# Making one operand of the out-projection's second token group on GpSimd instead of spilling and reloading it

### Which function is being tuned?

```python
xn = layernorm(x)                       # x: 8 sequences of 2048 tokens x 2048
# attention-like branch on xn
h  = layernorm(xn) * ln1_w + ln1_b
u  = h @ in_w + in_b                    # 2048 x 2048
y  = ssm_heads(u, A, Bm, Cm, Dm)        # 16 heads of 128: h = A h + B u, y = C h + D u
x1 = xn + y @ out_w + out_b             # the out-projection: 2048 x 2048
m  = layernorm(x1) * ln2_w + ln2_b
a  = x1 + gelu(m @ w1 + b1) @ w2 + b2   # hidden 8192
# expert branch on xn: 8 experts of rank 128, the top 2 of them weighted
f  = sum_e combine[:, e] * (xn @ Wa[e] @ Wb[e])
out = x + a + f
```

### What does the change do?

T4 of the second token group is no longer made by VectorE in the heads. It is neither spilled nor reloaded. GpSimd makes it, in eight subtractions of 128x512, in its program between the `out_w` loads of unit 9 and unit 10: all wait for the reloaded T2, the first four besides for the first product of unit 7, the last four for its fifth. The spill shrinks from three blocks of 8 x 128x512 to two.

```diff
@@ ssm_order: steps of the heads
     for k in range(7):
         put(12 * (k + 9), 0.0, "ta", 1, k)
-        put(12 * (k + 9), 0.0, "tb", 1, k)
@@ build_program
-    d_tsp = nc.dram_tensor("t_spill", [128, 3, 8, SEG], BF16).ap()
+    d_tsp = nc.dram_tensor("t_spill", [128, 2, 8, SEG], BF16).ap()
@@ sync
         def spill_t(k):
 
-            e.wait_ge(s["v_ot"], V_OT[("tb", 1, k)][1])
-            src = (pool3[:, 0:768].bitcast(BF16) if k == 7 else pool1[:, 14336:15872])
-            e.dma_start(out=d_tsp[:, :, k], in_=src.rearrange("p (a b) -> p a b", a=3)
+            e.wait_ge(s["v_ot"], V_OT[("ta", 1, k)][1])
+            src = (pool3[:, 0:512].bitcast(BF16) if k == 7 else pool1[:, 14336:15360])
+            e.dma_start(out=d_tsp[:, :, k], in_=src.rearrange("p (a b) -> p a b", a=2)
                         ).then_inc(s["tsp"], 16)
...
-        for sem, done, n, k, ks, at in (("tl0", 1, 1, 4, 4, 4 * D), ("tsp", 2, 0, 0, 8, 8 * D),
-                                        ("tl1", 1, 2, 0, 4, 0), ("tl1", 5, 2, 4, 4, 4 * D + SEG)):
+        for sem, done, n, k, ks, at in (("tl0", 1, 1, 4, 4, 4 * D), ("tsp", 2, 0, 0, 8, 8 * D)):
             e.wait_ge(s["p_o"], 49 + done)
@@ gpsimd
         for v in range(NT):
+            if v == 10:
+                e.wait_ge(s["tl0"], 32)
+                for k in range(8):
+                    if k in (0, 4):
+                        e.wait_ge(s["p_o"], 49 + (1, 5)[k // 4])
+                    e.tensor_tensor(O_(1, "T4", k), O_(1, "B21", k), O_(1, "T2", k), ALU.subtract
+                                    ).then_inc(s["g_t4"], 1)
@@ tensor: unit v, product j
                 elif v == 8 and j == 4:
-                    e.wait_ge(s["v_ot"], V_OT[("tb", 1, 7)][1])
+                    e.wait_ge(s["v_ot"], V_OT[("ta", 1, 7)][1])
                 elif v == 8 and j == 6:
-                    e.wait_ge(s["tl1"], 32)
+                    e.wait_ge(s["g_t4"], 8)
@@ vector: unit 0
             if v == 0:
                 operand_sums("ta", 1, 7)
-                operand_sums("tb", 1, 7)
```

More of the change, by code:

```diff
@@ L38 @@
 ) + tuple(f"hx{i}" for i in range(16)) + tuple(f"ho{i}" for i in range(16)) + (
-    "g_ident",
+    "g_ident", "g_t4",
     "v_const", "v_st", "v_nb", "v_tr", "v_rt", "v_lg", "v_comb",
@@ L260, in t_counts @@
     for st in [x for x in ssm if x[0] in ("ta", "tb")] + [
-            ("ta", 0, 7), ("tb", 0, 7), ("ta", 1, 7), ("tb", 1, 7)]:
+            ("ta", 0, 7), ("tb", 0, 7), ("ta", 1, 7)]:
         out[st] = (n, n + (3 if st[0] == "ta" else 1))
@@ L578, in T1_ @@
     def T1_(name, k):
-        if name in ("T1", "T2", "T4"):
-            return staged(("T1", "T2", "T4").index(name), k)
+        if name in ("T1", "T2"):
+            return staged(("T1", "T2").index(name), k)
         return O_(1, name, k)
@@ L798, in sync @@
                     spread(n + 4)
-            elif st[:2] == ("tb", 1):
+            elif st[:2] == ("ta", 1):
                 spill_t(st[2])
```

### What does the profiler show before the change?

One profiled execution on the slowest core, in us unless ns is written; L12 is line 12 of the kernel. 1 busy time (PEld: TensorE's weight loads), 2 busy tenths in 40 slices (PEclk: granted clock), 3 DMA queues, 4 the chain that ended last, 5 costly groups with the idle time before them and its releaser, 6 DMA issues.

```text
span 2393.0 us, 35479 instructions; the slowest of 8 cores (2380.6 to 2393.0 us)
## 1 busy us (share of the span) xinstructions
PE 2331.6 (97%) x11855; PEld 1098.7 (46%) x12088; DVE 1408.5 (59%) x2356; ACT 557.8 (23%) x806; POOL 207.0 (9%) x360
## 2 busy tenths in 40 slices
PE   5999999999999999999999999999999999999999
PEld 3545545444444444444444444444444444444444
DVE  5512364579889755545655654675665555565566
ACT  4624433211214231032023013003103202301300
POOL 0000001000000001101101101100011011011000
PEclk9999999999999999999999999999999999999999
DMA  8703225464635655555555454789864554554588
GB/s 207 171 10 52 32 38 102 91 144 84 144 98 136 138 88 88 88 89 88 88 89 87 85 88 86 162 170 186 185 131 85 87 86 85 87 86 87 89 187 217
DMA packets 126894, 259.90 MB, mean 109 GB/s; under 512 B 13305, under 2 KB 61945, under 8 KB 124162
## 3 DMA queue, kind: packets, MB, share of 16 engines
q0 software_dynamic: 63776, 170.98, 42.7%
q1 hardware_dynamic: 62946, 86.64, 12.2%
HBM read 395.99 MB, written 32.54 MB: 179 GB/s over the span
## 4 chain that ended last, share of the span: by engine, by line
PE 93%; DMA 4%; issue 1%; DVE 1%; ACT 0%; another core or an unknown queue 0%; DVEq 0%; POOL 0%; SPq 0%; POOLq 0%; ACTq 0%
PE pt_a L1412 50%; PE pt_b L1412 14%; PE pt_a L1280 6%; PE pt_b L1208 4%; PE pt_b L1191 4%; PE pt_a L1054 4%; PE pt_a L1309 2%; PE pt_b L1309 2%; PE pt_b L1280 2%; DMA pool<-in_w_p 1%; DMA pool<-x 1%; PE pt_a L1177 1%; DMA bufB<-t_spill 1%; DMA pool<-w_p 1%; PE pt_b L1339 1%
## 5 line engine op out<-in xcount | busy, mean ns | idle before, releaser
L1853 DVE TENSOR_TENSOR bufA<-pt_a,bufA 128x512 bf16<-128x512 f32 (+1 forms) x480 | 331.7, 691 | 439.2 <-PE pt_a L1412 422.9
L1412 PE MATMUL pt_a<-bufB,pool 128*128 128x512 bf16 x2202 | 503.8, 379 | 2.4
L1412 PE MATMUL pt_a<-pool 128*128 128x512 bf16 x1505 | 344.6, 379 | 1.7 <-DVE bufA L1853 0.2
L1412 PEld LDWEIGHTS pt_a<-bufB,pool 128*128 128x128 bf16 x2248 | 219.5, 98 | 262.8 <-issue 0.5
L2058 ACT ACTIVATE bufA<-pt_a 128x512 f32<-128x512 f32 x160 | 95.6, 597 | 819.8 <-PE pt_a L1412 817.3
L1412 PE MATMUL pt_a<-bufB,bufA 128*128 128x512 bf16 x1058 | 244.0, 379 | 1.2
L1412 PEld LDWEIGHTS pt_a<-pool 128*128 128x128 bf16 x1536 | 149.4, 98 | 177.7 <-issue 0.7
L2061 ACT ACTIVATE pool<-bufA,b_c 128x512 bf16<-128x512 f32 x192 | 138.5, 722 | 310.7 <-DVE bufA L1853 310.7
L1853 DVE TENSOR_TENSOR bufA<-pt_b,bufA 128x512 bf16<-128x512 f32 (+1 forms) x160 | 110.7, 692 | 149.1 <-PE pt_b L1412 146.5
L1412 PE MATMUL pt_a<-pool,bufA 128*128 128x512 bf16 x750 | 172.5, 379 | 0.9
L978 POOL DMA_DIRECT2D pool<-w_p x168 | 89.7, 538 | 930.4 <-PE pt_a L1412 903.2
(11 more groups left out here) (210 smaller groups left out, 2515.5 us busy)
## 6 DMA issues: line engine op xcount, KB each, us to landing
pool<-w_p POOLq DMA_DIRECT2D x172, 512.0 KB, 7.1
bufA<-w_p POOLq DMA_DIRECT2D x84, 512.0 KB, 7.2
pool<-x SPq DMA_DIRECT2D x16, 1024.0 KB, 10.2
pool<-out_w_p POOLq DMA_DIRECT2D x32, 512.0 KB, 7.4
pool<-in_w_p POOLq DMA_DIRECT2D x16, 512.0 KB, 9.3
bufA<-x SPq DMA_DIRECT2D x32, 256.0 KB, 5.6
out<-bufA SPq DMA_DIRECT2D x32, 256.0 KB, 4.7
bufB<-x SPq DMA_DIRECT2D x32, 256.0 KB, 11.5
```

Source lines behind the costliest of these rows:

```text
L1412: i = e.matmul(bank(u, x), wblk(u, b)[:, k * 128:(k + 1) * 128], X_(name, k) if up else H_(name, k), start=(k == 0 and j in (0, 1, 3)), st ...
L1853: e.tensor_tensor(out, bank(u, x), other, ALU.add).then_inc(s["v_rd"], 1)
```

### How long did it take before?

| quantity | value |
|---|---|
| time, median of 3 runs | 2518.98 us (2393.86 to 2837.61) |
| profiled execution, its time | 2394.56 us |
| its span, slowest core | 2393.0 us (cores 2380.6 to 2393.0) |
| mean granted clock of the cores | 0.997 to 0.999 |
| TensorE matmul busy | 2331.6 us, 97% |
| VectorE busy | 1408.5 us, 59% |
| ScalarE busy | 557.8 us, 23% |
| GpSimd busy | 207.0 us, 9% (360 instructions) |
| chain that ended last | TensorE 93%, DMA 4%, issue 1%, VectorE 1% |
| out-projection (matmuls of line 1280) | starts 507.5 to 710.0 us |

### What did the forecast say?

The prediction took TensorE, 97% busy, to bound the kernel; saved waits of 2.4 to 2.9 us of 2394.6, with nothing counted for VectorE, gave 2392 us. Range 2382 to 2530 us, within 2%: 0.95.

### What happened to the run time?

About level: a run takes 0.28% more time than it did.

The change made the kernel slightly slower: against the kernel before, 1.0028 with a 95% interval of 1.0018 to 1.0037, about 6.7 us of 2394. Over all ten executions each, the medians are 2400.69 us (2399.06 to 2737.06) and, for the kernel before, 2447.16 us (2391.93 to 2837.61); in some executions of either kernel the cores of one die ran at a lower clock, so every time and ratio from here on is of the others alone: 2400.34 against 2393.47 us. The profiled execution took 2400.59 us, its slowest core 2399.1 us (cores 2387.3 to 2399.1).

A forecast was written before the change was run, and what follows sets the result against it.

The forecast's parts named there:

- TensorE waits 2.4 us for the T4 reload, and that goes: At unit 8's seventh product: the 2.4 us wait for T4's reloaded second half goes, and part of a 0.5 us wait.
- T2 is there at about 602 us: Before GpSimd's subtractions: the T2 reload, issued first at 595 us, lands at about 602 us, an estimate.
- An operation takes at most 1.15 us, eight make 9 us: GpSimd's subtractions: a 128x128 operation took 0.287 us, so a 128x512 one at most 4 x 0.287 = 1.15 us.
- T4 is ready near 611 us, and the load behind it: T4 is ready near 611 us, before its use at 616.4; unit 10's out_w load moves from 605.9 to near 611.
- the margin of 3 us: Unit 10's out_w load needs some 8 us, lands at about 619 us; VectorE first reads it at 622.5 us.
- The sum is -2.4 to -2.9 us: Whole kernel: the 2.4 us wait and part of the 0.5 us saved, of 2394.6 us, about 0.1%.
- GpSimd over 2 us an operation, the load near 628 us, VectorE stalls, 2400 us: Rival in unit 9: VectorE's bf16 work slows GpSimd, T4 comes at 618 to 620 us; 6 us net, no chance given.
- VectorE's loss in the heads is worth nothing: In the heads VectorE loses eight operations of 0.42 us, 3.4 us; TensorE hardly waits for it there, so nothing counted.

### Why was the prediction wrong?

**The main cause.** The change made the kernel 6.7 us slower (ratio 1.0028), above all because GpSimd works in order and the load of unit 10's out_w stood behind T4, which came late. The load was issued at 618.86 us instead of 605.94, VectorE stood 5.88 us at its first read of those weights, ahead of additions that TensorE needed, and TensorE stood 5.93 us. With no subtractions at all (T4 left unmade) the kernel took 2388.04 us; with this load alone held back, a microsecond further than in the changed kernel, it took 2397.27 us. With the subtractions kept and the load ahead of them (and the start chosen so that the engines alternate), it took 2395.10 against 2400.34 us, so the place of the load is worth 4 to 5 us of the loss. The rest, and the reason why no saving was left even then, is that GpSimd and VectorE slow each other.

**Point by point**, the prediction's steps shortened.

- "TensorE waits 2.4 us for the T4 reload, and that goes": right. With the reload gone and no subtractions in its place the kernel took 2388.04 us, 0.9978 of before. That is 5.3 us, more than the 2.4 to 2.9 us counted, since TensorE ran below full clock after the wait (granted clock 0.81 in 618 to 627 us before, 1.00 without the wait); 24 matmuls took 7.0 us there in place of 5.34. Waits of 2.9 us and 1.7 us of clock make 4.6 of the 5.3 us. That share of the clock was left out of the sum.
- "T2 is there at about 602 us": it landed at 605.5 us, 11.5 us after its issue. In the slowest core's trace of the kernel before the same reload had landed 12.3 us after its issue, which already spoke against 602. GpSimd started at 605.69 us, 3.7 us behind the estimate.
- "An operation takes at most 1.15 us, eight make 9 us": right for GpSimd undisturbed (8.91 us for eight where VectorE was shut out), and wrong where it shares with VectorE, as here: 1.50 and 1.86 us, 13.2 us from the first to the last, 4.2 us more than counted. That the undisturbed figure came out is partly luck, for it was four times that of another operation with one input. The Trainium skill, GPSIMD Engine Reference, section "Elementwise — side-by-side cycle accounting", has some 2.6 cycles an element for two inputs at 1.2 GHz, which by estimate is 1.11 us for 512 elements; the undisturbed 1.15 us agree.
- "T4 is ready near 611 us, and the load behind it": this is the step that failed. Late T2 and slow operations together made it 618.86 us, 7.9 us later. The load then needed 10.5 us to land and not 8, which is another 2.4 us. VectorE came to read at 623.5 us, the load was there at 629.3: the margin of 3 us was used up three times over. The test: when the first four subtractions no longer waited for the half of T2 that they don't read, T4 was done at 611.4 us, the load went out at 611.30 us, and the kernel took 2392.24 us, ratio 0.9998. A load at the predicted moment did no harm.
- "The sum is -2.4 to -2.9 us": this failed too, even with the load on time. In that same run T4 and the load came at the predicted moments, and the kernel was level with the one before in place of 2.4 us faster, and 4.2 us above the kernel without subtractions. The prediction put at nothing what GpSimd's arithmetic does to VectorE. TensorE waited 4.3 us for a slowed VectorE in that run, and 1.81 us in unit 8 of the changed kernel.
- "GpSimd over 2 us an operation, the load near 628 us, VectorE stalls, 2400 us": the prediction named the way it went and the time, as the strongest way to the other side, and gave it no chance of its own. It took operations of only 1.5 to 1.9 us, because the late T2 did the rest; the load landed at 629.3 us. The error lies in weighing two estimates, each of which stood on the friendly side, against a margin of 3 us.
- "VectorE's loss in the heads is worth nothing": the profiles bear it out. In the kernel before, four cores did not wait for the T4 reload, and made T4 on VectorE in the heads; they took 2380.6 to 2385.5 us. The eight cores of the kernel without subtractions, spared that work, took 2380.5 to 2385.3 us.

**What fell on the way.** Putting the load ahead alone looked like the cure and was at most a small one: 2398.89 us. There GpSimd's eight subtractions shut VectorE out on seven cores, one operation of it took 8.57 us, and TensorE waited 7.95 us. Eight idle subtractions added to the kernel before did the same (2399.12 us, ratio 1.0042). So the arithmetic is a real second cost, of a size that hangs on the moment; in the changed kernel itself, where the engines alternate, it is directly the smaller part of TensorE's new waits (1.81 of 9.58 us), but slow operations made 4.2 us of T4's lateness too. Why one start leads to the block and another to alternating stays open.

### What carries over to other kernels?

Work given to an idle engine stands in that engine's program: ask what it issues next, when its reader needs that, and take the latest, not the likely, landing of what the work waits for. Give each piece of such work only the wait for what it reads. Price elementwise work on GpSimd beside a busy VectorE at one and a half times its undisturbed time, and expect VectorE's operations with two SBUF inputs to be held; a few hundred nanoseconds in the start decided here between 2395.1 and 2398.9 us.

### What did the runs show of the hardware?

- A 128x512 bf16 subtraction on GpSimd took 1.15 us with VectorE shut out and 1.5 to 1.86 us when they alternated. A VectorE operation with two SBUF inputs took 0.97 to 1.61 us in place of 0.68, or 1.57 to 2.18 in place of 1.22. VectorE operations with an operand in PSUM kept their 0.68 to 0.75 us.
- Eight GpSimd subtractions in a row can hold one VectorE operation until the last is done: 8.57 us, on seven cores in one kernel and on eight in another, each time with a start 0.9 us ahead of the VectorE operation. With a start 0.35 to 0.62 us ahead of it, or 1.2 us and more, they alternated.
- A wait of TensorE costs more than its length: after waits of 2.4, 5.93 and 7.95 us the matmuls next to run were at the lower of the clock's levels (1.2 in place of 2.4 GHz) for a while, 8 of them taking 3.25 us after the second and 3.57 us after the third, where 8 take 1.89. After waits of 1.81 to 1.86 us 8 matmuls took 1.89 us, as ever.
